# Closing blocks of engine programs without GpSimd's drain, in a vision tower on one core

**Profiler page.** The page is one execution under the profiler, slowest core; times in us unless marked ns, Lnnn a source line. Parts: engine busy times, 40 slices in busy tenths (PEclk is TensorE's granted clock), DMA queues, the critical chain, the costliest instruction groups (busy, mean ns, idle before and its releaser), DMA issues. The chain is left out here.

```text
span 735.4 us, 16732 instructions
## 1 busy us (share of the span) xinstructions
PE 629.3 (86%) x5322; PEld 333.9 (45%) x5322; DVE 565.0 (77%) x1090; ACT 455.5 (62%) x916; POOL 464.0 (63%) x445
## 2 busy tenths in 40 slices
PE   1599999999999999985479989997309999999991
PEld 1122222222222222221246656654209989989881
DVE  1278888888998888884179979998618888888870
ACT  0487777777777777740278757785106766766760
POOL 5846888888888888544600645556622666766663
PEclk9999999999999999995599989999659999999996
DMA  8033333333333330000179620101112222222200
GB/s 331 20 116 116 115 115 115 115 115 117 115 115 115 116 115 1 1 1 0 49 116 164 176 70 32 34 33 34 39 41 65 58 66 58 59 59 59 55 18 1
DMA packets 49062, 57.80 MB, mean 79 GB/s; under 512 B 31966, under 2 KB 44780, under 8 KB 46882
## 3 DMA queue, kind: packets, MB, share of 16 engines
q1 hardware_dynamic: 43410, 49.98, 22.8%
q0 software_dynamic: 5120, 6.84, 2.8%
q10 hardware_dynamic: 464, 0.13, 0.1%
HBM read 50.02 MB, written 10.28 MB: 82 GB/s over the span
## 5 line engine op out<-in xcount | busy, mean ns | idle before, releaser
L1701 POOL DMA_INDIRECT out<-orow,m_rows x96 | 107.7, 1122 | 78.1 <-ACT orow L1648 56.2
L631 PE MATMUL b_k<-x_px,w_kv 64*64 64x512 f32 x256 | 133.8, 607 | 0.0
L629 PE MATMUL b_v<-x_px,w_kv 64*64 64x512 f32 x256 | 133.8, 607 | 0.0
L630 PE MATMUL b_v<-x_px,w_kv 64*64 64x512 f32 x256 | 133.7, 606 | 0.0
L628 PE MATMUL b_k<-x_px,w_kv 64*64 64x512 f32 x256 | 133.7, 606 | 0.0
L1599 DVE TENSOR_TENSOR m_xs<-m_rows 128x768 f32<-128x768 f32 x96 | 91.5, 954 | 36.1 <-ACT m_rows L1629 17.9
L399 POOL TENSOR_TENSOR pre<-va 128x1024 f32<-128x1024 f32 x32 | 76.1, 2378 | 41.4 <-DVE va L485 41.4
L378 POOL TENSOR_TENSOR half_px<-x_px 128x1024 f32<-128x1024 f32 x32 | 75.8, 2369 | 36.0 <-DMA x_px<-in_x 30.2
L944 POOL DMA_INDIRECT rows_by_group<-r_pay,r_slot_i x64 | 70.3, 1098 | 43.8 <-DVE r_slot_i L1295 26.2
L485 DVE TENSOR_TENSOR va<-b_a,v_sb 128x512 f32<-128x512 f32 x128 | 84.9, 685 | 14.1 <-PE b_a L646 14.0
L471 DVE TENSOR_TENSOR qk<-b_k,q 128x512 f32<-128x512 f32 x128 | 86.7, 679 | 8.4 <-PE b_k L631 7.0
(11 more groups left out here) (234 smaller groups left out, 1584.3 us busy)
## 6 DMA issues: line engine op xcount, KB each, us to landing
x_px<-in_x SPq DMA_DIRECT2D x16, 2048.0 KB, 8.3
m_rows<-rows_by_group SPq DMA_DIRECT2D x96, 72.0 KB, 1.8
wt<-in_w2T SPq DMA_DIRECT2D x8, 512.0 KB
rows_by_group<-rows_by_group SPq DMA_DIRECT2D x1, 2286.0 KB, 10.2
out<-orow,m_rows POOLq DMA_INDIRECT x96, 2.4
rows_by_group<-r_pay,r_slot_i POOLq DMA_INDIRECT x64, 2.3
wt<-in_w2T SPq DMA_DIRECT2D x2, 256.0 KB
wt<-in_w2T SPq DMA_DIRECT2D x4, 128.0 KB
```

Of the source, the lines that this page charges most:

```text
L629: mm(b_v[i][HI, :], w_kv[LO, 1, LO], px(t, j, LO), start=True, stop=True)
L630: mm(b_v[i][LO, :], w_kv[HI, 1, HI], px(t, j, HI), start=True, stop=True)
L631: mm(b_k[i][HI, :], w_kv[HI, 0, HI], px(t, j, HI), start=True, stop=True).then_inc(done["kv_product"], 1)
L1701: nc.gpsimd.indirect_dma_start(out_d, bass.IndirectOffsetOnAxis(ap=rows[:, i, ID0:ID0 + 1].bitcast(I32), axis=0), orow[:, i, :], None, bou ...
```

**Starting point.**

| | us |
|---|---|
| timed runs | 731.04, 731.37, 736.54 |
| median | 731.37 |
| profiled execution, time | 737.16 |
| profiled execution, span of its instructions | 735.4 |
| TensorE busy in the span | 629.3 (86%) |
| VectorE busy | 565.0 (77%) |
| GpSimd busy | 464.0 (63%) |
| ScalarE busy | 455.5 (62%) |

**Task.**

```python
x = features.reshape(b, c, h, 4, w, 4)                # 32 images, 64 channels, 64x64 pixels
red = x.mean((3, 5))                                  # one token per 4x4 patch: 256 per image
q = layernorm(red) @ Wq.T
k, v = split(layernorm(patches) @ Wkv.T)              # 16 pixels per patch
h = red + softmax(q * scale @ k) @ v @ proj_w.T + proj_b

A = exp(-softplus(xn @ Wd + bd))                      # a scan over the 256 tokens of an image
hs = scan(A, (1 - A) * B * (xn @ Wx + bx))
h = h + (C * hs) @ Wy + by

for level in range(8):                                # a binary tree of 255 nodes, one path per token
    score = xn @ w1s[node] + b1s[node]
    out += (xn @ w2s[node] + b2s[node]) * gelu(abs(score))
    node = 2 * node + 1 + (score > 0)
h = h + out
```

**Change tried.** All four blocks are opened with an option that leaves out GpSimd's drain where the block closes.

```diff
@@ tokenizer
-        with nc.Block() as block:
+        with nc.Block(no_gpsimd_drain=True) as block:
@@ tokenizer
-    block = ctx.enter_context(nc.Block())
+    block = ctx.enter_context(nc.Block(no_gpsimd_drain=True))
```

**Forecast.** Inside the blocks TensorE, or what feeds it, sets the time; the change acts on two idle holes at the closes of blocks three and four. -3.64 - 7.89 + 0.15 = -11.4; 731.37 - 11.4 = 720.0 us, range 717 to 729.

**Outcome.** New time over old: 0.9828, so faster.

The changed kernel takes 720.96 us (median of 10 runs, 719.30 to 724.62) against 733.96 us for the kernel before in the same comparison (10 runs, 731.04 to 737.30). The ratio is 0.9828, 95% interval 0.9803 to 0.9853: 1.7% faster. 720.0 had been forecast, as 731.37 - 11.4. That the two times agree within 1 us is partly luck: here the kernel before took 2.6 us more than the 731.37 from which the forecast started, and the medians are 13.0 us apart, not 11.4. The profiled execution took 720.56 us, its span is 718.8, so 1.8 us lie around the span, as before.

What follows compares the result with a forecast made beforehand.

Steps and rivals of the forecast that it cites:

- Blocks one and two, nothing: Closes of blocks one and two: GpSimd's drain ends before VectorE's, so leaving it out gains nothing.
- Block three, 3.64 us: Close of block three: without the drain the release follows SyncE's arrival, SyncE starting at 541.97 instead of 545.61; 3.6 us gained.
- Block four, 7.89 less the event's 0.05: Close of block four: GpSimd's drain stands alone from 727.3 to 735.2; 7.9 us gone, one added event costing 0.05 us.
- The added events, 0.05 us a close: One event instruction on four engines at four closes, paid once per close; 0.15 us lost beyond block three's sum.
- The clock, nothing: TensorE's clock rise early in block four: taken as nothing, ends 1.2 us gained to 1.8 us lost.
- 82 ns for every DMA since the last drain, whatever their number: GpSimd's drains: length taken as settling work, some 82 ns for every indirect DMA since the drain before.
- the debt of 160: Unsettled DMAs if the drains are left out: 160 x 0.082 = 13.1 us.
- The bill comes back at a drain that stays: Rival: the next execution's drain at line 1747 pays 13.1 us for unsettled DMAs; 733.1 us, slower than before; chance 0.11.
- The end is only moved out of the span: Rival: block four's 7.9 us come back behind the span, only block three's gain stays; 727.9 us; chance 0.13.
- GpSimd's queue runs full: Rival: 160 DMAs without a drain overfill GpSimd's descriptor queue; hidden if it settles old ones, else a felt stall; chance 0.04.
- The stall that would have made the kernel slower: Full-queue case in block four: each issue waits 2.4 us for a landing; 116 us slower, or 36 for the last 10 pairs.

**Why the prediction was right, step by step, and where it was not.**

- **Blocks one and two, nothing:** right, 1.0009 (0.9991 to 1.0028) with the option there alone.
- **Block three, 3.64 us:** measured 3.65 in the profiles.
- **Block four, 7.89 less the event's 0.05:** measured 7.6 in the profiles. The branch that ends GpSimd's program is followed by its first event 0.4 us later (718.2 to 718.6), where the drain had followed at 0.2. With the option in block four alone the event follows at 0.2 (725.2 to 725.4), and from the last write's start to the span's end it is 725.5 - 722.98 = 2.5 us, so 7.9 are gained. The longer gap stands in both profiles of the changed kernel and in none in which GpSimd drained at block three's close or behind it; why is open.
- **The added events, 0.05 us a close:** at block one the first work stands 16.99 - 15.89 = 1.10 us behind the start of VectorE's last instruction, before 17.26 - 16.22 = 1.04.
- **The clock, nothing:** right for this pair of profiles, but by chance, and its row was misread. The mean clock of 0.92 over the 3.5 us from 553.5 means 0.56 us more at the lower level, so the rise came at about 554.0, 2.8 us behind TensorE's first turn and not 2.3. In the changed kernel a mean of 0.98 over 3.9 us puts it at about 545.3, 3.1 us behind the first turn at 542.15:

```profile
542.10:545.10 3.00, 2.95 (x14) 2.85 (x14) 2.61 (x4) 1.35 (x4) 0.00 (x0) 0.50 0.32 74
545.10:549.00 3.90, 3.90 (x47) 3.35 (x46) 3.88 (x7) 3.11 (x9) 0.00 (x0) 0.98 0.25 61
```

  In the second profile of the changed kernel, with the first turn at 542.49, it came 5.1 us behind:

```profile
542.40:547.60 5.20, 5.11 (x24) 4.98 (x25) 4.82 (x8) 3.53 (x9) 0.00 (x0) 0.50 0.33 74
547.60:551.00 3.40, 3.40 (x44) 3.06 (x43) 2.64 (x5) 1.91 (x5) 0.00 (x0) 1.00 0.29 65
```

  Block four's stretch goes with it: 179.3 to 179.4 us in the five profiles with the rise 2.8 to 3.6 us behind the first turn, 180.0 to 180.4 in the six with 4.7 to 5.4, and 180.7 in the one with 6.1. So this term is up to 1.4 us between two executions, with the option or without.
- **82 ns for every DMA since the last drain, whatever their number:** right for 48, 64, 96 and 128 DMAs between which the queue was never full (3.96, 5.3, 7.89 and 10.5 us), wrong beyond. This is the step that failed: the debt of 160 was put at 13.1 us, and a drain that finds it takes 8.56. It priced a rival and not the forecast, so the forecast did not suffer.
- **The bill comes back at a drain that stays:** it does not. 188 ns at line 1747, in a program that ends with its last DMAs unsettled.
- **The end is only moved out of the span:** it is not, 1.8 us around the span with and without the last drain.
- **GpSimd's queue runs full:** it does, at the 113th DMA, for 0.46 us, hidden behind a pair's 0.87 us of idle time. The estimate of 113 from figures of the Trainium skill (DMA: Bandwidth & Descriptors, sections on terms and on the descriptor swizzle; SBUF — State Buffer, section on SBUF size) agrees with the trace to the DMA. The stall that would have made the kernel slower was seen only in a burst of copies, 2.8 us once in 113. In the changed kernel the DMAs that the queue still held from block three had all landed before block four began.

**What to carry to other kernels.**

A drain of GpSimd at a barrier takes time by the number of DMAs it has issued since the last one (82 ns each here, as long as its queue has not been full), even when all have landed, and it costs the kernel only that by which it ends after everyone else: look for stretches in which no engine is busy, and ask the queue rows what stands in them. Where semaphores already show that the data have landed, leave the drain out, or put it where GpSimd has nothing else to do; both measured the same here (0.9854 and 0.9847). Before leaving it out, count the DMAs: a queue that fills for the first time is a new event in the trace, hidden here, visible in a tight burst.

**What the runs showed of the hardware that was not expected.**

- A drain takes 82 ns for a settled DMA of 256 bytes as for one of 128 rows.
- Full at 113 DMAs of 128 partitions: clearing those of an earlier phase took GpSimd 0.12 to 0.46 us, clearing a burst of 113 of its own 2.83 us, where settling 96 in a drain takes 7.9. So clearing at a filling is much cheaper for each DMA than the drain, though a drain behind a partial clearing took longer than those left would explain (8.56 and 3.89 us).
- With the same closes of blocks one and two, the last scatter started between 532.4 and 539.2 us in eight profiles, while the stretch from SyncE's first step in block four to the last write's start was 179.3 to 180.7 us in all twelve. Both go by when TensorE's clock was at its lower level: profiles of single executions must be compared stage by stage.
